# Normalised tokens split into f16 parts before the transpose, in the FFN of a decoder layer

## What was changed

The normalised tokens are split in SBUF, ahead of the transposes: ScalarE rounds a block to f16, GpSimd subtracts to get the low part, TensorE transposes both parts as f16 (eight 128x128 transposes that fill one bank), and VectorE copies both out with two copies. The transposes stand ahead of the tile's last unit instead of behind it. ScalarE's and GpSimd's new instructions stand at the head of their tiles. w_high and w_low become two halves of one tensor.

```diff
--- before.py
+++ after.py
@@ -139,8 +139,8 @@
 
         x_all = sb("x_all", [P, NB, D])
         ctx_all = sb("ctx_all", [P, NB, E])
-        w_high = sb("w_high", [P, KD, 3 * D], F16)
-        w_low = sb("w_low", [P, KD, 3 * D], F16)
+        w_parts = sb("w_parts", [P, 2, KD, 3 * D], F16)
+        w_high, w_low = w_parts[:, 0], w_parts[:, 1]
         v_gu = sb("v_gu", [P, IT, 2, KD, P], F16)
         s_gu = sb("s_gu", [P, OT, KD])
         s_dn = sb("s_dn", [P, DGP, KD])
@@ -664,8 +664,8 @@
 
 
 
-        z_high = w_high[:].rearrange("p k o -> p (k o)")[:, 0:2 * KD * GT].rearrange("p (n k q) -> p n k q", n=2, k=KD)
-        z_low = w_low[:].rearrange("p k o -> p (k o)")[:, 0:2 * KD * GT].rearrange("p (n k q) -> p n k q", n=2, k=KD)
+        z_parts = w_parts[:].rearrange("p s k o -> p s (k o)")[:, :, 0:2 * KD * GT].rearrange("p s (n k q) -> p s n k q", n=2, k=KD)
+        z_high, z_low = z_parts[:, 0], z_parts[:, 1]
         f_dve = Steps(sem("stats_dve"), "stats")
         n_dve = Steps(sem("norm_dve"), "mean_var var z")
         l_dve = Steps(sem("low_dve"), "low")
@@ -1147,6 +1147,32 @@
         fz = bias[:, 0:2 * D].rearrange("p (c d) -> p c d", c=2)
         squares = bias[:, 2 * D:3 * D]
         b_z, b_y = 1, 4
+        fz_parts = words[:].rearrange("p w c -> p (w c)").bitcast(F16)[:, 0:2 * D].rearrange("p (s d) -> p s d", s=2)
+        m_pool = Steps(sem("norm_low_pool"), "low", first=2 * GB)
+
+        def act_z_high(act, b, z):
+            act.wait_ge(*n_dve.after(b, "z"))
+            act.wait_ge(*n_pe.after(b - 1, "zt"))
+            nc.scalar.copy(fz_parts[:, 0, :], z).then_inc(n_act.sem, 1)
+
+        def pool_z_low(pool, b, z):
+            pool.wait_ge(*n_act.after(b, "high"))
+            nc.gpsimd.tensor_tensor(fz_parts[:, 1, :], z, fz_parts[:, 0, :], ALU.subtract).then_inc(m_pool.sem, 1)
+
+        def pe_z_parts(pe, b, bank16):
+            pe.wait_ge(*m_pool.after(b, "low"))
+            for s in range(2):
+                for k in range(KD):
+                    last = nc.tensor.transpose(bank16[:, s * D + k * P:s * D + (k + 1) * P], fz_parts[:, s, k * P:(k + 1) * P], ident16)
+            last.then_inc(n_pe.sem, 1)
+
+        def dve_z_parts(dve, b, bank16):
+            n, c = b // GB, b % GB
+            dve.wait_ge(*n_pe.after(b, "zt"))
+            for s in range(2):
+                last = nc.vector.tensor_copy(z_parts[:, s, n % 2, :, c * P:(c + 1) * P],
+                                             bank16[:, s * D:(s + 1) * D].rearrange("p (k q) -> p k q", k=KD))
+            last.then_inc(l_dve.sem, 1)
 
 
 
@@ -1238,6 +1264,9 @@
                 for m, unit in enumerate(UNITS):
                     if n and m % 2 == 0:
                         pe_down(pe, n - 1, it, m // 2)
+                    if m == Z_UNIT + 2 and next_z(n, it) is not None:
+                        pe.wait_ge(*unit_done(at, UNITS[Z_UNIT]))
+                        pe_z_parts(pe, next_z(n, it), banks16[b_z])
                     if next_z(n, it - 1) is not None and m == Z_UNIT - 4:
                         pe.wait_ge(*l_dve.after(next_z(n, it - 1), "low"))
 
@@ -1250,10 +1279,6 @@
                     g, values = m // 2, v_gu[:, it, m % 2, m // 2, :]
                     nc.tensor.matmul(unit_bank(n, m)[:], values, z_high[:, n % 2, g, :], start=True, stop=False)
                     nc.tensor.matmul(unit_bank(n, m)[:], values, z_low[:, n % 2, g, :], start=False, stop=True).then_inc(t_pe.sem, 1)
-                b = next_z(n, it)
-                if b is not None:
-                    pe.wait_ge(*unit_done(at, UNITS[Z_UNIT]))
-                    pe_transposed(pe, b, fz[:, b % 2], banks[b_z])
 
         def dve_out(dve, n, c):
             b = n * GB + c
@@ -1271,12 +1296,12 @@
 
             def tokens_next(b):
                 if b is not None:
-                    dve.wait_ge(*n_pe.after(b - 2, "zt"))
+                    dve.wait_ge(*m_pool.after(b - 2, "low"))
                     dve_scale(dve, b, n_dve, n_pool, fz[:, b % 2], fmv, frstd)
 
             def low_next(b):
                 if b is not None:
-                    dve_low(dve, b, banks[b_z])
+                    dve_z_parts(dve, b, banks16[b_z])
 
             def tile(n, it, slot):
                 at = n * IT + it
@@ -1336,6 +1361,8 @@
 
             def tile(n, it, slot):
                 at = n * IT + it
+                if next_z(n, it) is not None:
+                    act_z_high(act, next_z(n, it), fz[:, next_z(n, it) % 2])
                 act.wait_ge(*h_pool.after(at - 2, "h"))
                 scaled(n, it, "g0", gate[:, slot, :])
                 scaled(n, it, "u0", up[:, slot, :])
@@ -1355,8 +1382,6 @@
                     act_take(act, n - 1, 3)
                 if n >= 2 and it < GB:
                     act_squares(act, n - 2, it)
-                if next_z(n, it) is not None:
-                    act_high(act, next_z(n, it), banks[b_z])
             if n < NG:
                 tiles(act, n, tile)
             else:
@@ -1399,6 +1424,8 @@
 
             def tile(n, it, slot):
                 at = n * IT + it
+                if next_z(n, it) is not None:
+                    pool_z_low(pool, next_z(n, it), fz[:, next_z(n, it) % 2])
                 if next_z(n, it + 1) is not None:
                     pool_rstd(pool, next_z(n, it + 1), n_dve, n_pool, frstd, fvar)
                 if before(n, it, 2)[0] >= 0:
@@ -1447,7 +1474,7 @@
 
             @block.gpsimd
             def _(pool):
-                for steps in (t_pool, h_pool, l_pool, o_pool):
+                for steps in (t_pool, h_pool, l_pool, o_pool, m_pool):
                     steps.start(pool)
                 for n in range(NG + 1):
                     pool_turn_ffn(pool, n)
```

## The computation

```python
x = x + self_attention(layernorm(x))
x = x + cross_attention(layernorm(x), ctx)
z = layernorm(x)
w_gu, w_down = dequant_fp4(...)            # [2816, 512], [512, 1408]
gate, up = split(z @ w_gu.T)               # 1408 each
h = silu(gate) * up
y = h @ w_down.T
x = x + y / sqrt(mean(y * y) + 1e-6)
```

## The kernel as it stood

| | |
|---|---|
| median of 3 runs | 794.63 us |
| the profiled execution, its own time | 796.07 us |
| its span on the core | 793.9 us |
| TensorE busy (matmuls) | 715.5 us, 90% |
| VectorE, ScalarE, GpSimd busy | 71%, 58%, 47% |
| 535 to 600 us: TensorE, VectorE, ScalarE, GpSimd busy | 60.64, 40.80, 31.96, 42.51 of 65 us |
| 600 to 665 us: the same | 62.18, 41.60, 33.92, 39.57 of 65 us |
| granted TensorE clock in these two stretches | 0.97 and 1.00 |
| idle of TensorE that VectorE's low part (L690) ended, 8 blocks | 4.4 us |

### One profiled run, no edit

How to read it: one execution, slowest core, us unless ns; L and a number is a source line. 1 busy time by engine, 2 the same in 40 slices (tenths; PEclk the granted TensorE clock), 3 DMA queues, 4 the chain that set the end, 5 groups by cost and what they waited for, 6 DMA issues and landing times. The chain is left out here.

```text
span 793.9 us, 16421 instructions
## 1 busy us (share of the span) xinstructions
PE 715.5 (90%) x5774; PEld 412.0 (52%) x5774; DVE 560.6 (71%) x932; ACT 456.9 (58%) x740; POOL 373.6 (47%) x389
## 2 busy tenths in 40 slices
PE   5788999999999999999997646998999989999997
PEld 4454565555555555555564322224555545555575
DVE  4878988888888888888888555765765666655631
ACT  5555775666656666566677425765445554555540
POOL 0333354434444344443442312997655665656641
PEclk9998999999999999999999768999999999999999
DMA  9600000000000000000000000000000000000111
GB/s 295 215 12 11 2 8 1 1 1 0 1 0 1 1 0 1 0 1 1 1 2 2 2 0 1 1 1 1 1 0 1 1 0 28 27 0 1 47 73 41
DMA packets 17337, 15.54 MB, mean 20 GB/s; under 512 B 10751, under 2 KB 11018, under 8 KB 17294
## 3 DMA queue, kind: packets, MB, share of 16 engines
q1 hardware_dynamic: 15710, 11.84, 4.8%
q10 hardware_dynamic: 1584, 3.15, 1.1%
HBM read 10.59 MB, written 4.19 MB: 19 GB/s over the span
## 5 line engine op out<-in xcount | busy, mean ns | idle before, releaser
L1290 DVE SCALAR_TENSOR_TENSOR gate<-bank,s_gu,gate 128x512 f32<-128x512 f32 x132 | 98.9, 749 | 88.4 <-PE bank L1252 76.6
L1251 PE MATMUL bank<-w_high,v_gu 128*128 128x512 f16 x352 | 136.0, 386 | 10.8 <-DVE w_low L690 4.4
L1252 PE MATMUL bank<-w_low,v_gu 128*128 128x512 f16 x352 | 134.1, 381 | 0.0
L741 DVE TENSOR_REDUCE xneg_max<-bank 128x8 f32<-128x1024 f32 x64 | 77.9, 1218 | 20.4 <-PE bank L429 20.2
L876 ACT ACTIVATE xprob<-bank 128x1024 f32<-128x1024 f32 x64 | 65.6, 1025 | 31.7 <-PE bank L436 31.5
L1330 ACT ACTIVATE up_last<-bank,s_gu 128x512 f32<-128x512 f32 x44 | 30.3, 689 | 91.7 <-PE bank L1252 91.7
L1410 POOL TENSOR_TENSOR up_last<-up,up_last 128x512 f32<-128x512 f32 x44 | 56.9, 1294 | 54.4 <-ACT up_last L1330 54.4
L1251 PEld LDWEIGHTS bank<-w_high,v_gu 128*128 128x128 f16 x352 | 34.1, 97 | 92.5 <-DVE gate L1290 25.3
L1216 PE MATMUL bank<-wd_high,h_high 128*128 128x512 f32 x132 | 75.9, 575 | 2.6 <-DVE gate L1290 2.6
L989 POOL TENSOR_TENSOR by_sin<-qk,cst 128x256 f32<-128x256 f32 x64 | 51.7, 828 | 55.2 <-DVE qk L709 55.2
L384 PE MATMUL bank<-w_high,z_high 128*128 128x512 f16 x192 | 74.2, 387 | 3.3 <-DVE w_low L371 2.4
(11 more groups left out here) (152 smaller groups left out, 1608.2 us busy)
## 6 DMA issues: line engine op xcount, KB each, us to landing
out<-ctx_all SPq DMA_DIRECT2D x16, 256.0 KB, 2.0
x_all<-in_x SPq DMA_DIRECT2D x1, 3584.0 KB, 14.2
raw_w<-in_L_attn_Wqkv_w ACTq DMA_DIRECT2D x3, 1024.0 KB, 10.2
bias<-in_L_attn_Wqkv_b SPq DMA_DIRECT2D x1, 768.0 KB, 10.0
words<-in_L_ffn_gate_up_packed SPq DMA_DIRECT2D x11, 64.0 KB, 3.0
x_all<-in_x SPq DMA_DIRECT2D x1, 512.0 KB, 9.0
xq_stack<-xmax_rows SPq DMA_DIRECT2D x32, 4.0 KB, 1.7
words<-in_L_ffn_down_packed SPq DMA_DIRECT2D x11, 32.0 KB, 3.4
```

The costliest lines, as they stand in the source:

```text
L741: nc.vector.tensor_reduce(xneg_max[:].rearrange("p (u h) -> p u h", u=2)[:, :, XG * j:XG * (j + 1)], x01[:].rearrange("p (u g k) -> p u g ...
L1251: nc.tensor.matmul(unit_bank(n, m)[:], values, z_high[:, n % 2, g, :], start=True, stop=False)
L1252: nc.tensor.matmul(unit_bank(n, m)[:], values, z_low[:, n % 2, g, :], start=False, stop=True).then_inc(t_pe.sem, 1)
L1290: nc.vector.scalar_tensor_tensor(acc[:, slot, :], unit_bank(n, m)[:], s_gu[:, w * IT:(w + 1) * IT, :][:, it, g:g + 1], acc[:, slot, :], AL ...
```

## Timing with the edit

Run time went down by 0.56%.

| | before | after |
|---|---|---|
| median, six runs each | 794.71 us (794.54 to 797.14) | 791.18 us (787.43 to 792.84) |
| ratio | | 0.9944, 95% interval 0.9925 to 0.9963 |
| span of the profiled execution | 793.9 us | 787.5 us |
| PE busy | 715.5 us | 715.1 us |
| FFN stretch (below), as profiled | 217.09 us | 210.55 us |

The changed kernel is faster by 0.56%, 4.5 us by the ratio, with an interval from 2.9 to 6.0 us (0.0037 and 0.0075 of 794.7). The forecast was 791.9 us.

The account below looks back on a forecast made before the run. TensorE was taken to bound the FFN's second and third token groups. Minus 4.4 us of waits plus 1.7 us (0.8 for the unit wait, 0.9 for transposes) gave minus 2.7 us: 791.9 us, range 790.3 to 793.8.

Parts of the forecast that it names:

- The wait should go whole: FFN, second and third token groups: TensorE's eight waits for the bank vanish, as it would be free near 583.2.
- Minus 4.4 us: FFN, second and third token groups: the gain from removing TensorE's eight waits for the bank, 4.4 us in all.
- Plus 0.1 us each: TensorE's transposes: eight f16 ones take 0.46 us where four f32 ones held the issue 0.35 us; 0.9 us in all.
- 0.1 us: Before each set of transposes, TensorE waits for the unit that holds the bank: about 0.1 us, 0.8 us over eight.
- Both have room: ScalarE's copy ahead of two evictions and GpSimd's added subtraction of about 1.2 us are done before TensorE needs them.
- The strongest way to the other side: ScalarE waits for tokens at tile heads; eight tiles lose 1 us each, not 0.55: about 798 us; slower overall given 0.09.

## Afterwards

### Why the prediction was wrong in its size and right in its mechanism

The main cause of the measured outcome: TensorE no longer waits for bank 1. Eight times it had stood until ScalarE, late in its queue, and then VectorE had read the transposed tokens. From tile times, the waits cost 5.8 us and the new one 0.8 us, and the FFN's steady part became 4.89 us shorter. A kernel with the f16 parts, but with the transposes behind the last unit, gained 4.76 us in that part; with the bank's read given back to ScalarE at the end of its tile and then VectorE, and nothing else changed, 3.20 us of that went again and 1.56 us were left.

- "The wait should go whole." Right: none is left in the trace. The margin was smaller than forecast. The prediction had TensorE come to the bank about 0.5 us later, at least 0.8 us after VectorE was done. But the transposes only change places with the last unit, so TensorE comes later by the 0.1 us of the u2 wait alone; VectorE was done at 579.93 and TensorE came at 580.44, 0.5 us later.
- "Minus 4.4 us" for it. This step was mis-sized, and it is the larger part of the miss: the waits cost 5.8 us. 4.4 us was the idle time in front of eight matmuls, and the profile lets a matmul's record reach 0.38 us past its start, while the next issues after 0.22 us. Each wait hid 0.16 us under that tail, 1.3 us over eight, which makes 5.7; tile times show 5.8 us.
- "Plus 0.1 us each" for eight f16 transposes in place of four f32 ones, 0.9 us in all. This step was mis-sized too. 0.35 us was read from the start of the f32 transposes to the next matmul's record, whose own start lies early: the matmul after that one starts 0.32 us behind it, against 0.42 us where no transposes stand ahead. By tile times the four took 0.45 us, and the eight f16 ones held the issue 0.45 us as well, from 578.41 to the next matmul at 578.86. The term was close to nothing.
- "0.1 us" of new waiting for unit u2, 0.8 us. Right: at the one set of transposes read, TensorE could have started at 578.31 and did at 578.41, and tile times give 0.55 minus 0.45 us.
- "Both have room" for ScalarE and GpSimd. Right: no wait of TensorE goes back to them.
- The sum is therefore 5.8 minus 0.8, 5.0 us by these terms and 4.89 measured, where 2.7 was forecast. The measured ratio, 0.9944, is 4.5 us on before's median and agrees with it within its interval of 2.9 to 6.0 us. The medians alone, 794.71 and 791.18, differ by 3.5 us.
- The range, 790.3 to 793.8 us, left little room below for the larger gain or for spread; the three runs of before known then were 794.54 to 794.95 us. The changed kernel's eleven runs spread from 787.4 to 793.1 us, at granted clocks of 0.976 to 0.966, while its FFN stretch was the same within 0.02 us in two profiles. In six profiles of kernels that are alike up to there, the FFN stretch began anywhere from 536.73 to 540.48 us. So most of the spread arises ahead of the change. Why the ten later runs of before spread less (794.8 to 797.4 us) stays open; only one profile of it was taken.

The strongest way to the other side was that ScalarE waits for tokens at the head of a tile and its lateness is passed on, at 1 us a tile and about 798 us in all. It did not come. In the changed kernel ScalarE waited 2.1 us in all for the tokens and TensorE lost nothing by it. In the kernel with the transposes behind the last unit it waited 10.3 us, and VectorE up to 1.34 us for ScalarE; one of the two tiles with the longest wait took 0.25 us more than the others, the other one no more.

The parts of the change overlap. Moving the f32 transposes one unit earlier, with ScalarE's read right behind them, gained 4.54 us alone. The split with VectorE alone reading, the transposes left where they were, gained 4.76 us alone. Either makes the bank free in time, so together they gain 4.89 us and not 9.

### What to carry to other kernels

When a bank is handed back late, look first at where its reader stands in its own queue: here ScalarE's read stood behind an eviction and, at two blocks of eight, a sum of squares, and moving two calls gave 93% of what a new data path gave. Price a stall on a pipelined engine by the distance between starts, against an undisturbed repeat of the same tile, and not by the idle column. Where a difference of 5 us meets a spread of 5 us between runs, compare a stretch that begins behind the clock's changes.

### What the runs showed of the hardware

VectorE's scaling of the tokens, in f32 from SBUF to SBUF, took a median of 744 ns before and 1,806 ns with the transposes earlier:

```profile
L663 DVE TENSOR_SCALAR bias<-x_all,fmv,frstd x8: 735/744/767, 554.2 to 651.1; 128x512 f32<-128x512 f32 x8
```

```profile
L663 DVE TENSOR_SCALAR bias<-x_all,fmv,frstd x8: 747/1806/1825, 549.5 to 642.4; 128x512 f32<-128x512 f32 x8
```

(Columns: shortest, median and longest in ns, first and last start.) In that kernel's timeline it now meets a GpSimd operation:

```profile
570.76 1.81 DVE L663 TENSOR_SCALAR bias<-x_all,fmv,frstd 128x512 f32<-128x512 f32 x1
570.78 1.29 POOL L1409 TENSOR_TENSOR up_last<-up,up_last 128x512 f32<-128x512 f32 x1 [1.53 <-ACT up_last L1329]
```

The excess, about 1.06 us, is most of GpSimd's 1.29 us, and the scaling ends 0.50 us after GpSimd does (572.57 and 572.07). In the kernel with the split and the transposes behind the last unit the median was 1,369 ns, again ending 0.49 us after a GpSimd operation that it overlapped (568.66 and 568.17). ScalarE's rounding, which waits for it, came late there; ScalarE's waits for the scaling grew from 2.1 us in the changed kernel to 10.3 us. The changed kernel's scaling took 760 ns; in the tile looked at, GpSimd started 0.42 us behind it, and GpSimd's operation took 1.50 us in place of 1.27. The Trainium skill, page "SBUF — State Buffer", section "SBUF: two separate sides", says that a VectorE operation in a mode that uses two ports, or with two SBUF inputs, and a GpSimd operation take one shared pair of SBUF ports under an exclusive lock: whichever starts first holds it for its whole instruction, and the other blocks. The trace agrees that the scaling was held up, 1,806 ns against 744; in which mode it ran isn't shown. The record of the blocked operation begins 0.02 us ahead of the one it waits for, so the order of starts in the trace doesn't tell who holds the ports.

Two 512-column f16 copies out of PSUM took 0.75 us together on VectorE, 0.37 us each (one record is 0.415 us, and they overlap), while its f32 subtraction out of PSUM took 0.69 us. The Trainium skill, page "VectorE: DVE Perf Modes", section "Why PSUM operands drop a tier", puts PSUM operands at twice the plain rate at most and f32 ones at the plain rate. The trace is in line with it, 0.37 against 0.69 us, but the two are different operations, so the type alone isn't shown to be the cause.

A half-clock stretch can fall or stay away after the same idle time. In all six profiles TensorE idled 2.65 or 2.66 us ahead of the second group. A granted clock of 0.76 over 7 us followed in the trace of the kernel before, and of 1.00 in that of the changed one. The first tile, which all six kernels run alike, took 7.94 us in the one and 6.29 or 6.30 us in the other and in the four further profiles.
